# Four-layer graph network: chain low sums moved to ScalarE and GpSimd, lent PSUM banks mapped anew, one addition and one residual moved

### Which function is being tuned?

```python
def gated(x, adj, theta, W_h, W_t, b_t):          # layers 0 and 2
    norm = ((adj.sum(-1) + 1e-6) ** -0.5)[..., None]   # layer 0: sum of |adj|
    f_hom = (adj @ ((x @ theta) * norm)) * norm
    f_het = x @ W_h
    gate = sigmoid(x @ W_t + b_t)
    return elu(gate * f_hom + (1 - gate) * f_het)

def chain(h, adj, W, conv_w, conv_b):             # layer 1
    curr = h @ W.T
    adj_norm = adj / (adj.sum(2, keepdims=True) + 1e-9)
    out = conv_w[0] * curr
    for k in range(1, 4):
        curr = adj_norm @ curr
        out = out + conv_w[k] * curr
    out = out + conv_b[0]
    return where(out >= 0, out, 0.2 * out)

def plain(x, adj, weight, bias):                  # layer 3
    return adj @ (x @ weight) + bias

for layer in (gated, chain, gated, plain):
    x = layernorm(x + layer(x, adj, ...))
```

### What does the change do?

Five things are moved.

1. In the last product of the chain layer, VectorE read each bank twice (low half, then high half, both added to `side`). Now ScalarE reads the low half into a free part of `gate` (`last_low_sum`), VectorE reads the high half once, after ScalarE, and GpSimd adds the low sum to `side` (`add_low`).
2. The banks that the weight stage borrows are mapped anew, for x results and for logits, with waits that follow the actual user before.
3. In place 0's product GpSimd adds `side` to the mixed tiles (`add_side`), where VectorE did.
4. In place 1, the residual of pair 2 of place 0 goes from the product to the weight stage (after tile 6), and the masks of a tile come after its remainder instead of before its logits.
5. GpSimd's order follows: inverse deviations and the low part of a weight matrix stand at other places.

The core of the diff:

```diff
@@ -333,17 +335,32 @@
+        def last_low(t):
+            return last_lows[:, t % (T - LOW_BUFFERS - 2), :]
         def idle_bank(step, t):
...
-        def x_banks(step):
-            return x_ps + ([idle_bank(step, 1)] if step.gated else [logit_ps, idle_bank(step, 2)])
         def x_bank(step, t):
-            return x_banks(step)[t % len(x_banks(step))]
+            if step.gated:
+                return (x_ps[0], x_ps[1], idle_bank(step, 1))[t % 3]
+            return (x_ps[0], x_ps[1], logit_ps, idle_bank(step, 0 if t < 4 else 2))[t % 4]
+        def x_user_before(step, t):
+            return max((e for e in range(t) if x_bank(step, e) is x_bank(step, t)), default=None)
+        def logit_in(step, t):
+            return {1: idle_bank(step, 0), 3: idle_bank(step, 0), 5: idle_bank(step, 0),
+                    6: idle_bank(step, 2)}.get(t, logit_ps)
         def logit_bank(step, t):
-            return (logit_ps, idle_bank(step, 2))[t % 2][:, 0:D]
+            return logit_in(step, t)[:, 0:D]
+        def logit_user_before(step, t):
+            return max((e for e in range(t) if logit_in(step, e) is logit_in(step, t)), default=None)
...
@@ -382,7 +399,7 @@
             if step.layer == 0:
-                return ()
+                return (6,) if step.place else ()
             if step.before().layer == LAST:
...
@@ -506,12 +522,16 @@
-                if t >= banks:
-                    pe.wait_ge(dve_f.sem, dve_f.at(step, t - banks + 1))
+                user = x_user_before(step, t)
+                if user is not None:
+                    pe.wait_ge(dve_f.sem, dve_f.at(step, user + 1))
                 elif t == 0 and step.before():
                     pe.wait_ge(dve_f.sem, dve_f.at(step.before(), T))
-                elif t == banks - 1 and step.before():
-                    pe.wait_ge(dve_last.sem, dve_last.at(step.before(), T - 1 if step.gated else T))
+                elif t >= 2 and step.before():
+                    for b in range(PRODUCT_BANKS):
+                        if x_bank(step, t) is idle_bank(step, b):
+                            pe.wait_ge(dve_last.sem, dve_last.at(step.before(), T - PRODUCT_BANKS + b + 1))
                 tile = slice(t * P, (t + 1) * P)
...
@@ -525,10 +545,11 @@
-                    if t >= 2:
-                        pe.wait_ge(dve_logit.sem, dve_logit.at(step, t - 1))
-                    elif t == 1 and step.before():
-                        pe.wait_ge(dve_last.sem, dve_last.at(step.before(), T))
+                    user = logit_user_before(step, t)
+                    if user is not None:
+                        pe.wait_ge(dve_logit.sem, dve_logit.at(step, user + 1))
+                    elif t and step.before():
+                        pe.wait_ge(dve_last.sem, dve_last.at(step.before(), T - 2 if t == 1 else T))
                     for n, (x_part, w_part, k) in enumerate(parts):
...
@@ -537,14 +558,17 @@
                 n = stage * T + t - PRODUCT_BANKS
-                if stage == 0 and t == 1 and step.gated:
-                    last_there = max(x_tile for x_tile in range(T) if x_bank(step, x_tile) is idle_bank(step, 1))
-                    pe.wait_ge(dve_f.sem, dve_f.at(step, last_there + 1))
-                    return
-                if stage == 0 and t == 2:
-                    if step.gated:
-                        pe.wait_ge(dve_logit.sem, dve_logit.at(step, T))
-                    return
+                if stage == 0 and t < PRODUCT_BANKS:
+                    bank = idle_bank(step, t)
+                    x_users = [e for e in range(T) if x_bank(step, e) is bank]
+                    logit_users = [e for e in range(T) if step.gated and logit_in(step, e) is bank]
+                    if x_users:
+                        pe.wait_ge(dve_f.sem, dve_f.at(step, x_users[-1] + 1))
+                    if logit_users:
+                        pe.wait_ge(dve_logit.sem, dve_logit.at(step, logit_users[-1] + 1))
+                    if x_users or logit_users:
+                        return
                 if n < 0:
...
@@ -854,6 +878,22 @@
+            def last_low_sum(step, t):
+                n = step.last_stage * T + t
+                act.wait_ge(pe_product.sem, pe_product.at(step, n + 1))
+                buffers = T - LOW_BUFFERS - 2
+                if t >= buffers:
+                    act.wait_ge(pool_last.sem, pool_last.at(step, t - buffers + 1))
+                else:
+                    act.wait_ge(dve_sum.sem, dve_sum.at(step, step.last_stage * T))
+                    if step.place > SLOTS:
+                        act.wait_ge(pool_last.sem, pool_last.at(step.before(), T))
+                nc.scalar.activation(last_low(t), whole_bank(step, step.last_stage, t)[:, D:2 * D], ACT.Copy,
+                                     scale=norms[:, step.slot, CONV + step.last_stage + 1, t:t + 1]
+                                     ).then_inc(act_low.sem, 1)
             def high_link(step, stage, t):
...
@@ -1126,6 +1170,9 @@
                 dve.wait_ge(act_low.sem, act_low.at(step, n + 1))
+                if n == 2 and step.place > SLOTS:
+                    dve.wait_ge(pool_last.sem, pool_last.at(step.before(), T))
                 nc.vector.scalar_tensor_tensor(links[:, n % LINK_BUFFERS, :], product_bank(step, stage, t),
...
@@ -1149,16 +1196,12 @@
                 s = step.slot
-                source = whole_bank(step, stage, t)
+                source = product_bank(step, stage, t)
                 n = stage * T + t
-                dve.wait_ge(pe_product.sem, pe_product.at(step, n + 1))
+                dve.wait_ge(act_low.sem, act_low.at(step, n + 1))
                 dve.wait_ge(dve_sum.sem, dve_sum.at(step, n - T + 1))
-                tap = norms[:, s, CONV + stage + 1, t:t + 1]
-                nc.vector.scalar_tensor_tensor(side[:, t, :], source[:, D:2 * D], tap,
-                                               side[:, t, :], ALU.mult, ALU.add).then_inc(dve_sum.sem, 1)
-                dve.wait_ge(dve_sum.sem, dve_sum.at(step, n + 1))
-                nc.vector.scalar_tensor_tensor(side[:, t, :], source[:, 0:D], tap,
+                nc.vector.scalar_tensor_tensor(side[:, t, :], source, norms[:, s, CONV + stage + 1, t:t + 1],
                                                side[:, t, :], ALU.mult, ALU.add).then_inc(dve_last.sem, 1)
...
@@ -1181,10 +1224,10 @@
                                                gate[:, t, :], ALU.mult, ALU.mult).then_inc(dve_last.sem, 1)
-                if t % 2 == 1:
+                if t % 2 == 1 and step.place:
                     dve.wait_ge(dve_last.sem, dve_last.at(step, t + 1))
                     nc.vector.tensor_tensor(mixed[:, u % 2], mixed[:, u % 2], pair(side, u),
-                                            ALU.add).then_inc(dve_mix.sem, 1)
+                                            ALU.add).then_inc(pair_mixed.sem, 1)
...
@@ -1215,7 +1258,7 @@
                 elif step.layer == CHAIN:
-                    dve.wait_ge(dve_last.sem, dve_last.at(step, 2 * u + 2))
+                    dve.wait_ge(pool_last.sem, pool_last.at(step, 2 * u + 2))
                     nc.vector.scalar_tensor_tensor(to, pair(side, u), LEAKY_SLOPE, pair(side, u), ALU.mult,
...
@@ -1250,13 +1293,17 @@
                 for t in range(T):
-                    for tile in looked_at(step, False, t):
-                        mask(*tile)
+                    if step.place == 0:
+                        for tile in looked_at(step, False, t):
+                            mask(*tile)
                     if step.gated:
...
                     remainder(step, 0, t, x_bank(step, t)[:, 0:D], norm_of(step, t) if step.gated else 1.0)
+                    if step.place == 1:
+                        for tile in looked_at(step, False, t):
+                            mask(*tile)
                     if step.place == 3 and t == SUMS_AFTER:
...
@@ -1283,8 +1330,8 @@
                             mask(*tile)
-                        if step.place == 1 and t in (0, 2):
-                            residual(before, 2 + t // 2)
+                        if step.place == 1 and t == 0:
+                            residual(before, 3)
                         read_last(step, t)
...
@@ -1366,6 +1413,13 @@
+            def add_side(step, u):
+                pool.wait_ge(dve_last.sem, dve_last.at(step, 2 * u + 2))
+                pool.wait_ge(pool_gate.sem, pool_gate.at(step, u + 1))
+                nc.gpsimd.tensor_tensor(mixed[:, u % 2], mixed[:, u % 2], pair(side, u),
+                                        ALU.add).then_inc(pair_mixed.sem, 1)
             def inverse_deviation(step, u):
...
@@ -1408,6 +1462,11 @@
                 last.then_inc(side_made.sem, 1)
+            def add_low(step, t):
+                pool.wait_ge(dve_last.sem, dve_last.at(step, t + 1))
+                nc.gpsimd.tensor_tensor(side[:, t, :], side[:, t, :], last_low(t), ALU.add).then_inc(pool_last.sem, 1)
...
@@ -1437,7 +1496,7 @@
```

(45 more changed lines are left out.)

### Where does the old version spend its time?

One profiled execution on the slowest core, in us unless ns is written; L12 is line 12 of the kernel. 1 busy time (PEld: TensorE's weight loads), 2 busy tenths in 40 slices (PEclk: granted clock), 3 DMA queues, 4 the chain that ended last, 5 costly groups with the idle time before them and its releaser, 6 DMA issues.

```text
span 309.0 us, 5135 instructions; the slowest of 8 cores (307.4 to 309.0 us)
## 1 busy us (share of the span) xinstructions
PE 288.1 (93%) x1736; PEld 255.0 (83%) x1736; DVE 231.9 (75%) x523; ACT 182.2 (59%) x400; POOL 116.4 (38%) x205
## 2 busy tenths in 40 slices
PE   2799898999989999998999999999999999999990
PEld 2688797889988888888778888889998998888990
DVE  0689289978996988799786679874788479984473
ACT  2689759895889574134554413586469862733531
POOL 0153626428621200017750001454223513876753
PEclk9999999999999999999999999999999999999998
DMA  6999999991000000000000000000000000000033
GB/s 183 302 336 337 341 297 327 322 290 43 2 1 2 0 0 0 2 1 0 2 1 0 0 3 0 0 2 0 2 0 3 1 0 3 0 0 2 21 152 106
DMA packets 6845, 23.84 MB, mean 77 GB/s; under 512 B 672, under 2 KB 1056, under 8 KB 6560
## 3 DMA queue, kind: packets, MB, share of 16 engines
q1 hardware_dynamic: 4608, 15.08, 15.2%
q0 software_dynamic: 2208, 8.39, 8.8%
HBM read 21.37 MB, written 2.10 MB: 76 GB/s over the span
## 4 chain that ended last, share of the span: by engine, by line
PE 61%; DVE 14%; DMA 8%; ACT 6%; issue 4%; POOL 3%; SPq 1%; DVEq 0%; POOLq 0%; ACTq 0%
PE product_ps L586 22%; PE product_ps L591 13%; PE product_ps L641 9%; PE x_ps L519 6%; DMA adj<-in_adj_t 4%; DMA stage_adj<-in_adj_rows 4%; PE product_ps L519 2%; PE turn_ps L476 2%; PE logit_ps L533 2%; PE product_ps L533 2%; DVE xt_lo L1057 2%; ACT f_parts L771 1%; PE x_ps L677 1%; DVE mixed L1182 1%; DVE y L1219 1%
## 5 line engine op out<-in xcount | busy, mean ns | idle before, releaser
L586 PE MATMUL product_ps<-f_parts,adj 128*128 128x512 f32 x384 | 90.3, 392 | 0.9 <-DVE gate L1129 0.7
L586 PEld LDWEIGHTS product_ps<-f_parts,adj 128*128 128x128 f32 x384 | 71.2, 188 | 16.1 <-DVE gate L1129 1.1
L591 PE MATMUL product_ps<-f_parts,adj 128*128 128x256 f32 x512 | 66.9, 286 | 1.0 <-DMA adj<-in_adj_t 0.7
L591 PEld LDWEIGHTS product_ps<-f_parts,adj 128*128 128x128 f32 x512 | 62.8, 191 | 2.2 <-issue 1.0
L1373 POOL TENSOR_SCALAR rstd<-mean_var 128x2 f32<-128x2 f32 x31 | 8.0, 259 | 131.8 <-DVE mean_var L1234 126.8
L842 ACT ACTIVATE x<-y,shift,rstd 128x256 f32<-128x256 f32 x62 | 33.8, 593 | 33.7 <-POOL shift L1379 33.6
L733 ACT ACTIVATE xt_hi<-turn_ps 128x512 fp32r<-128x512 f32 x24 | 14.1, 595 | 40.5 <-PE turn_ps L476 40.5
L641 PE MATMUL product_ps<-adj,f_parts 128*128 128x512 f32 (+1 forms) x160 | 30.5, 348 | 0.2 <-DVE f_parts L1063 0.2
L641 PEld LDWEIGHTS product_ps<-adj,f_parts 128*128 128x128 f32 x160 | 25.6, 190 | 4.2 <-DVE f_parts L1063 0.6
L854 ACT ACTIVATE gate<-product_ps,norms 128x256 f32<-128x256 f32 x32 | 14.6, 470 | 20.8 <-PE product_ps L586 20.6
L519 PE MATMUL x_ps<-w_hi,xt_hi 128*128 128x512 f32 (+1 forms) x64 | 24.6, 385 | 2.2 <-DVE w_lo L1240 2.0
(11 more groups left out here) (146 smaller groups left out, 617.4 us busy)
## 6 DMA issues: line engine op xcount, KB each, us to landing
stage_adj<-in_adj_rows SPq DMA_DIRECT2D x16, 512.0 KB, 9.0
adj<-in_adj_t POOLq DMA_DIRECT2D x8, 512.0 KB, 9.6
adj<-in_adj_t POOLq DMA_DIRECT2D x2, 2048.0 KB, 14.5
x<-in_x SPq DMA_DIRECT2D x4, 512.0 KB, 6.5
stage_adj<-in_late SPq DMA_DIRECT2D x1, 1024.0 KB, 6.7
out<-x SPq DMA_DIRECT2D x1, 1024.0 KB, 3.9
out<-x SPq DMA_DIRECT2D x3, 256.0 KB, 2.2
gate<-in_wide SPq DMA_DIRECT2D x1, 512.0 KB, 6.4
```

Source lines behind the costliest of these rows:

```text
L586: last = nc.tensor.matmul(whole_bank(step, stage, t), block, f, start=m == 0, stop=m == T - 1)
L591: last = nc.tensor.matmul(product_bank(step, stage, t), block, f, start=(m == 0 and part is f_hi), stop=(m == T - 1 and part is f_lo))
```

### How long did it take before?

| What | Value |
| --- | --- |
| Time, median of 3 executions | 310.36 us (310.24 to 310.64) |
| The profiled execution's own time | 310.77 us |
| Span of its slowest core, first to last instruction | 309.0 us |
| Spans of the 8 cores | 307.4 to 309.0 us |
| Mean granted TensorE clock, per core | 0.992 to 0.997 |
| TensorE busy (matmul) | 288.1 us, 93% |
| VectorE busy | 231.9 us, 75% |
| ScalarE busy | 182.2 us, 59% |
| GpSimd busy | 116.4 us, 38% |
| One GpSimd product of two 128×512 float32 tiles in SBUF | 1336 ns (mean of 12) |
| One VectorE `scalar_tensor_tensor` with a 128×256 PSUM source | 474 to 481 ns |
| One VectorE addition of 128×512 in SBUF (`mixed` plus `side`) | 690 ns |
| Chain that ended last, by engine | PE 61%, DVE 14%, DMA 8%, ACT 6%, issue 4%, POOL 3% |

### Faster or slower?

About level: a run takes 0.40% more time than it did.

The changed kernel took 311.48 us (median) where the kernel before took 310.61 us beside it, a ratio of 1.0040 with a 95% interval of 1.0026 to 1.0054: it is slower by about 1.2 us by the ratio (0.9 us by the two medians). The ratio leaves out the executions in which half of the chip ran at a lower clock (one of the ten of the kernel before, 324.79 us), and the medians don't. In a second comparison, on another chip, the ratio was 1.0044 (1.0022 to 1.0066).

The account below looks back on a forecast made before the run. TensorE was taken to bound these stretches, so only its waits could be won: 0.7 + 0.5 + 0.8 = 2.0 us, of which 1.8 us kept for small GpSimd collisions, giving 308.6 us; range 307.3 to 310.3 us.

Parts of the forecast that it names:

- TensorE's own work does not change and only its standstills can be won: Whole kernel: TensorE's work stays the same; only its standing still can be taken back, four waits, 3.9 us together.
- Place 1's weight stage gains 0.7 us: Second logit tile of place 1: a 1.4 us wait goes, a 1.0 us wait behind ScalarE partly replaces it; 0.7 us counted.
- The residual leaves VectorE's full product stage: Fifth x tile of place 2 waits for VectorE's first remainder; with a residual gone from VectorE's product, 0.5 of 0.8 us won.
- Place 3's weight stage gains 0.8 us: Fourth x tile of place 3: VectorE sheds 8 reads of 0.48 us, so 0.8 of the 1.0 us wait goes.
- The chain through GpSimd in place 3's first product: A 0.7 us wait there stays: GpSimd's low sums use up its 1.93 us of idle time, so 0 us gained.
- The strongest way to the other side: GpSimd, slower than VectorE, delays place 1's exponentials, norms and gates; TensorE waits about 3 us; 311.5 us; slower overall: 0.11.
- The bank waits: Three TensorE waits, in place 1 (1.4 us), place 2 (0.8 us) and place 3 (1.0 us), were to go.

### Why was the prediction wrong?

The prediction was 308.6 us, 1.8 us faster; the kernel became about 1.2 us slower (ratio 1.0040, 1.0026 to 1.0054).

**The main cause.** One part of the change makes the loss: the residual of pair 2 (adding x to the layer's result, and the statistics of the norm, for tiles 4 and 5 of place 0) moved into the weight stage of place 1, ahead of the last logit tile. On the slowest core it holds VectorE from 67.57 to 70.07 us; the last logit, the tanh behind it, the gates and the first read of the product's banks all come later, and the next residual stands right behind. Before the change VectorE read the last logit tile 0.25 us after the product began, and now 3.4 us after it. TensorE, with a shorter weight stage behind it, stood still for 2.6 us, and the product of place 1 grew from 18.34 to 20.3 us. On five of eight cores the granted clock fell behind this standstill from 1.00 to 0.50 (1.2 GHz) for 3.4 or 6.8 us, and there the product took 21.6 to 23.05 us. The time is that of the slowest core, so the fallen clock counts. With this one part undone the product took 18.81 us and the kernel the same time as before the change (ratio 1.000, 0.9971 to 1.0029); with this part alone added to the kernel before, the product took 22.05 us and the kernel was slower by 0.59% (0.32% to 0.87%). So this part makes the loss; why no gain was left without it stands below.

**Step by step.**

- *TensorE's own work does not change and only its standstills can be won.* The first half held: the long products of place 2 took 45.44 and 45.45 us. The second half left out that new standstills can arise, and that a standstill can cost more than its length, through the clock.
- *Place 1's weight stage gains 0.7 us, and the rest turns into a wait of about 1.0 us for a bank behind ScalarE.* It gained 0.67 us in the median (17.86 for 18.53 us), between 0.2 and 1.2 us by core. The size came true and the wait did not: no core of the changed kernel stood still for a bank behind ScalarE. The old wait of 1.4 us gave way to one of 0.2 to 0.6 us at a logit tile on five cores, and, by the difference, to 0.2 to 0.5 us of smaller pauses.
- *The residual leaves VectorE's full product stage, which makes place 2's weight stage 0.5 us shorter.* This is the step that failed. The direction came true and the size was too small (7.22 to 5.82 us, 1.4 us), but not for the reason given: with the residual of pair 2 moved and that of pair 3 one pair of tiles later, this stage took 7.22 us as before, and with both put back too. And the price at the place where the residual went was never put into the sum. The profile before had the means to find it: VectorE was busy for 14.80 of 17.0 us in that weight stage, and the move put six steps, 2.5 us from start to end, ahead of a logit tile for which ScalarE and GpSimd were then waiting. In the sum stood −0.5 us; the two stages together gave 3.28 − 1.40 = +1.9 us.
- *Place 3's weight stage gains 0.8 us.* It gained 1.16 us (6.97 to 5.81 us).
- *The chain through GpSimd in place 3's first product uses up its 1.93 us of idle time and costs nothing.* It cost 0.94 us (46.95 to 47.89 us). The idle time that was counted lies ahead of the last of GpSimd's first terms. The deviation that ScalarE needs comes earlier, where GpSimd had worked for 10.5 us without a pause of more than 0.22 us; it was ready 4.5 us after TensorE began the product before the change and 6.4 us after it in the changed kernel, since TensorE began 1.2 us earlier and GpSimd's low sums stood ahead of it, and ScalarE waited 1.35 us. With GpSimd's two steps for plain norms moved out of that queue, these products took 46.90 us.
- *The strongest way to the other side is GpSimd's slower addition in place 0, 311.5 us.* The time came true, the reason did not: with VectorE adding the side again, the product of place 1 still took 21.80 us with a wait of up to 2.8 us. That the time lay near this rival's is luck.

Sum of the medians: −0.67 + 3.28 − 1.40 − 1.16 + 0.94 = +1.0 us, beside a measured loss of 0.8 to 1.7 us by the interval.

**Where the expected gain went.** The bank waits did go. But with the residuals put back, weight stage and product of place 1 together took 37.04 us (36.87 before the change), and those of place 3 53.84 us (53.92 before). In the weight stage of place 2 the bank wait of 0.81 us went, but one of 1.24 us for VectorE came (0.17 us before), and the stage took 7.22 us as before. TensorE came earlier to the next thing for which VectorE, ScalarE and GpSimd needed just as long as before. Only when GpSimd's queue was shortened too did a gain stay: that kernel took 0.9978 (0.9957 to 0.9998) of the time before.

### What carries over to other kernels?

A wait taken from the busiest engine is won only if the engines that feed its next stage come earlier too: follow the chain behind the removed wait to the next hand-over, and add it to the sum. When a step moves from one stage to another, price it where it arrives, by what stands behind it in that engine's order and who waits for that. And idle time counts as slack only ahead of the very step that is needed, not anywhere in the queue.

### What did the runs show of the hardware?

In both executions of the changed kernel each of the 8 cores stood still for 2.4 to 2.7 us in all in the product of place 1, after tens of us at a granted clock of 1.00 (in one of the two, four cores spent 0.2 to 0.7 us of it some us earlier, in a wait for a DMA transfer, and one core all of it). On five of eight cores the clock then fell to 0.50 (1.2 GHz) and stayed there for 3.4 us, on two of them for 6.8 us; on three cores it didn't fall, and which cores these were differed between the two executions. A core with waits of 0.7 and 1.7 us fell, and one with 2.6 us did not. The fall cost 1.3 to 1.7 us on top of the wait where it lasted 3.4 us, and 2.8 us where it lasted 6.8 us. With the residual moved alone, waits of 2.5 to 2.9 us were followed by a fall on six of eight cores. Waits of 1.10, 1.19 and 0.79 us spread over one product were followed by no fall, nor was the single wait of 1.4 us in the kernel before; but one core of another kernel fell at 38.9 us behind waits of 0.61 and 1.20 us. So the length of a single wait doesn't tell in these runs whether the clock falls. The Trainium skill says on its page "TensorE: Matmul & The Clock Gate", section "What's actually happening", that a clock gate in front of the array follows how busy it has been lately; the traces agree with that in that each fall to 0.50 in these products stood behind waits; they don't show why three of eight cores kept 1.00.

VectorE's residual step with two SBUF inputs of 128×512 took 0.68 us alone and 1.67 to 1.81 us while GpSimd multiplied tiles of the same size in SBUF. Not every such step is hit: two additions in the midst of GpSimd's products took 0.77 and 0.93 us. The Trainium skill says on its page "SBUF — State Buffer", section "SBUF: two separate sides", that such a step and a GpSimd step that reads SBUF shut each other out for a whole instruction; the traces agree with the long steps, since 1.77 us is 0.69 us plus 1.08 us, which is most of one GpSimd step of 1.37 us. Additions of 128×256 on GpSimd took 0.80 us each (mean of 16; 0.74 us for most), where half of its 128×512 step had led to an estimate of 0.67 us.
